# MoE token shift on one core: whole token rows gathered and laid out within SBUF, one bfloat16 token number, seven PSUM banks in turn, and the last tile in two halves

**Profile.** One profiled execution on the slowest core, in us unless ns is written; L12 is line 12 of the kernel. 1 busy time (PEld: TensorE's weight loads), 2 busy tenths in 40 slices (PEclk: granted clock), 3 DMA queues, 4 the chain that ended last, 5 costly groups with the idle time before them and its releaser, 6 DMA issues.

```text
span 890.2 us, 10818 instructions
## 1 busy us (share of the span) xinstructions
PE 881.3 (99%) x3923; PEld 725.6 (82%) x3923; DVE 732.5 (82%) x1018; ACT 417.3 (47%) x645; POOL 520.0 (58%) x470
## 2 busy tenths in 40 slices
PE   8999999999999999999999999999999999999997
PEld 5888888887888888888888888888888888888886
DVE  6876855869898989898989898989898988889862
ACT  6865656645344444344444434343535353535350
POOL 2000006677777777767676767677777677772411
PEclk9999999999999999999999999999999999999999
DMA  8675549765857585858484848485757575764521
GB/s 273 197 263 193 195 148 304 242 212 193 272 173 275 167 268 173 267 160 282 143 287 141 293 141 288 151 278 166 265 169 261 180 248 189 242 197 171 174 87 47
DMA packets 72517, 186.40 MB, mean 209 GB/s; under 512 B 10384, under 2 KB 10640, under 8 KB 72464
## 3 DMA queue, kind: packets, MB, share of 16 engines
q1 hardware_dynamic: 44672, 101.79, 35.7%
q0 software_dynamic: 27648, 83.91, 27.4%
q10 hardware_dynamic: 144, 0.00, 0.0%
HBM read 152.11 MB, written 33.55 MB: 209 GB/s over the span
## 4 chain that ended last, share of the span: by engine, by line
PE 94%; DVE 2%; DMA 2%; ACT 1%; issue 1%; POOL 0%; SPq 0%; POOLq 0%; ACTq 0%
PE acc L847 31%; PE acc L849 31%; PE acc L848 31%; DMA raw<-w_value 1%; DMA gates<-wr_raw 1%; DMA xT<-xs_t 1%; PE rt_bank L919 0%; DVE mix L701 0%; DVE xr_lo L711 0%; DVE hid L746 0%; ACT xr_hi L448 0%; DVE h_lo L750 0%; DVE wv_lo L717 0%; ACT wv_hi L470 0%; POOL out L390 0%
## 5 line engine op out<-in xcount | busy, mean ns | idle before, releaser
L383 POOL DMA_INDIRECT pair_even<-pairs,row_pair x128 | 141.6, 1106 | 163.8 <-DVE row_pair L675 125.1
L847 PE MATMUL acc<-wv_hi,h_hi 128*128 128x512 f32 x512 | 199.3, 389 | 0.8 <-DVE h_lo L750 0.8
L847 PE MATMUL acc<-xk_hi,wk_hi 128*128 128x512 f32 x512 | 199.5, 390 | 0.0
L849 PE MATMUL acc<-xk_hi,wk_lo 128*128 128x512 f32 x512 | 199.4, 389 | 0.0
L848 PE MATMUL acc<-wv_lo,h_hi 128*128 128x512 f32 x512 | 199.3, 389 | 0.0
L849 PE MATMUL acc<-wv_hi,h_lo 128*128 128x512 f32 x512 | 199.2, 389 | 0.0
L848 PE MATMUL acc<-xk_lo,wk_hi 128*128 128x512 f32 x512 | 199.2, 389 | 0.0
L482 ACT ACTIVATE hid<-acc 128x512 f32<-128x512 f32 x128 | 76.7, 599 | 260.1 <-PE acc L849 260.1
L383 POOL DMA_INDIRECT pair_odd<-pairs,row_pair x128 | 139.4, 1089 | 43.5 <-issue 38.7
L390 POOL DMA_INDIRECT out<-xrow,row_tok x64 | 85.6, 1338 | 113.2 <-DVE xrow L761 103.8
L746 DVE TENSOR_TENSOR hid<-hid 128x512 f32<-128x512 f32 x128 | 88.4, 691 | 50.7 <-ACT hid L482 49.0
(11 more groups left out here) (120 smaller groups left out, 1231.5 us busy)
## 6 DMA issues: line engine op xcount, KB each, us to landing
raw<-w_key SPq DMA_DIRECT2D x64, 512.0 KB, 4.8
raw<-w_value SPq DMA_DIRECT2D x64, 512.0 KB, 4.0
xT<-xs_t SPq DMA_DIRECT2D x13, 1026.0 KB, 7.6
gates<-gate SPq DMA_DIRECT2D x8, 1024.0 KB, 5.4
gates<-wr_raw SPq DMA_DIRECT2D x8, 1024.0 KB, 5.2
xT<-xs_t SPq DMA_DIRECT2D x11, 256.5 KB, 5.6
pair_even<-pairs,row_pair POOLq DMA_INDIRECT x128, 3.3
pair_odd<-pairs,row_pair POOLq DMA_INDIRECT x128, 3.0
```

The lines of the kernel that those rows point to most:

```text
L383: pool.indirect_dma_start(pair[e % 2][:, i, :], None, pairs, bass.IndirectOffsetOnAxis(row_pair[:, a:a + 1], 0)).then_inc(s_pair[e % 2], 16)
L847: pe.matmul(bank[:, :], hi, m_hi, start=first, stop=False)
L849: return pe.matmul(bank[:, :], lo, m_hi, start=False, stop=last)
```

**Starting point.**

| what | value |
|---|---|
| time, median of 3 runs | 890.86 us (890.31 to 891.37) |
| profiled execution: its own time, and its span | 891.91 us, 890.2 us |
| granted TensorE clock, mean | 0.999 |
| busy over the span: PE, PEld, DVE | 881.3 us (99%), 725.6 us (82%), 732.5 us (82%) |
| busy over the span: ACT, POOL | 417.3 us (47%), 520.0 us (58%) |
| first stage, 50 to 100 us | PE 50.00 us busy, DVE 37.29, ACT 33.61, DMA share 0.62, 203 GB/s |
| second stage, 550 to 640 us | PE 90.00 us busy with 399 matmuls, DVE 79.90, ACT 38.92, POOL 66.69, DMA share 0.68, 222 GB/s |
| the end, 870 to 891 us | PE 14.78 us busy, DVE 4.33, POOL 3.91, DMA share 0.13 |
| all waits of TensorE's matmuls in the span | 1.3 us for the zeros of the warm-up, then 0.8, 0.4, 0.4 and 0.3 us, once each |

**Task.**

```python
# x: (8, 1024, 512) float32, token_ids: (8, 1024), E = 16 experts, D = 512, F = 1024, C = 512 slots each
xprev = jnp.concatenate([shift_state[:, None, :], x[:, :-1]], axis=1)
dxprev = xprev - x
xk = x + dxprev * time_maa_k
xr = x + dxprev * time_maa_r
e_idx = token_ids.reshape(N) * HASH_PRIME % E
onehot = (e_idx[:, None] == jnp.arange(E)[None, :]).astype(jnp.int32)
pos = jnp.take_along_axis(jnp.cumsum(onehot, axis=0), e_idx[:, None], axis=1)[:, 0] - 1
slot = jnp.where(pos < C, e_idx * C + pos, E * C)
buf = jnp.zeros((E * C + 1, D)).at[slot].set(xk.reshape(N, D))
expert_in = buf[:E * C].reshape(E, C, D)
h = jnp.square(jax.nn.relu(jnp.einsum('ecd,edf->ecf', expert_in, w_key)))
expert_out = jnp.einsum('ecf,efd->ecd', h, w_value)
y = concatenate([expert_out.reshape(E * C, D), zeros])[slot].reshape(B, T, D)
r = jax.nn.sigmoid(jnp.einsum('btd,ed->bte', xr, w_recept))
return x + r * y
```

**Patch.**

- `gather_rows` fetches, for each tile of 128 slots, whole token rows of 4 KB (previous row and own row, interleaved by quarters) in four indirect DMAs per expert. `lay_out`, on SyncE's queue, then copies them within SBUF in 16 transfers into the one buffer `pair`, in the layout that `mix_xk` reads. The rows land in `rows_first` for the first expert and in `rows_next` for all others. `lay_out(e + 1)` stands in SyncE's order before the load of the sixth weight chunk of expert e.
- The token number of each slot is carried as one bfloat16 whose bits hold it, so `invert` has 64 moving columns instead of 128, and `spread`, its inputs (`select`, `tok_f`, the quarter) and `ident` are gone; `row_tok` comes out of the bits by a shift and an addition.
- All accumulators take seven banks in turn (`receptance_bank`, `up_bank`, `down_bank`), with the waits moved to match, and the four sigmoids of a group stand apart in ScalarE's order.
- The last row tile of the last expert is computed in two halves of 256 columns, each with its own result and scatter; the final waits stand on SyncE.

```diff
@@ -67,20 +67,32 @@
     CHUNK = F
     FPC = CHUNK // D
     NCH = KD + KF // FPC
-    N_CONST = 8
-    PE_COUNT, PE_DROP, PE_INVERT, PE_SPREAD = 12, 22, 41, 44
-    DVE_ROUTE = (6, 8, 14, 16, 18, 19, 24, 25, 26, 28, 29, 30, 32, 33, 34, 36, 37, 42, 45)
+    N_CONST = 6
+    EXP_BASE = 63
+    TOKEN_SHIFT = 23 - (J.bit_length() - 1)
+    TOKEN_BASE = EXP_BASE * J
+    PE_COUNT, PE_DROP, PE_INVERT = 12, 22, 40
+    DVE_ROUTE = (6, 8, 14, 16, 18, 19, 24, 25, 26, 28, 29, 30, 32, 33, 34, 36, 41)
     HALF = C // 2
     WARM = 8
-    SIG_AFTER = [g * KD + min(5 + g, 2 * KD - 1) for g in range(G)]
+    BANKS = 7
+    SIG_AFTER = [(KD + 1, KD + 2, KD + 3, KD + 3)] + [
+        tuple(g * KD + a for a in (KD + 2, KD + 2, KD + 3, KD + 3)) for g in range(1, G)]
     FIRST_XK = (60, 61, 62, 63)
+    LAY_OUT_FIRST = 12
     FIRST_KEY = (46, 49, 52, 55)
+    TAIL = ((0, D // 2), (D // 2, D))
     with ExitStack() as ctx:
         def sb(name, shape, dt):
...
@@ -120,7 +130,7 @@
             xr_lo = p1("xr_lo", [P, 2, KD, C], F32R)
-        pair_odd = sb("pair_odd", [P, SB, 2 * DQ], F32)
+        rows_next = sb("rows_next", [P, ST, 2 * D], F32)
         wv_hi = sb("wv_hi", [P, KF, D], F32R)
         wv_lo = sb("wv_lo", [P, KF, D], F32R)
         hid = sb("hid", [P, H_SLOTS, C], F32)
...
@@ -164,36 +175,43 @@
             empty = rt("empty", [P, E])
             empty_incl = rt("empty_incl", [P, E])
             empty_excl = rt("empty_excl", [P, E])
-            lane = rt("lane", [P, 1])
             slot_pos = rt("slot_pos", [P, ST])
-            select = rt("select", [P, Q, Q, BLOCK])
-            lane_i = rt("lane_i", [P, 1], I32)
-            quarter_i = rt("quarter_i", [P, 1], I32)
-            quarter = rt("quarter", [P, 1])
-            tok_j = rt("tok_j", [P, A])
-            tok_f = rt("tok_f", [P, A])
+            tok_i = rt("tok_i", [P, A], I32)
             zeros = rt("zeros", [P, P + C], BF16)
         id_i = wide["id_i"][:, :]
         wk_hi = sb("wk_hi", [P, KD, F], F32R)
         wk_lo = sb("wk_lo", [P, KD, F], F32R)
         xrow = sb("xrow", [P, ST, D], F32)
-        pair_even = sb("pair_even", [P, SB, 2 * DQ], F32)
+        pair = sb("pair", [P, SB, 2 * DQ], F32)
         prev_t = sb("prev_t", [P, 2, C], F32)
         cur_t = sb("cur_t", [P, 2, C], F32)
+        with ExitStack() as first:
+            rows_first = first.enter_context(nc.sbuf_tensor("rows_first", [P, ST, 2 * D], F32))
         xk_hi = sb("xk_hi", [P, KD, C], F32R)
         xk_lo = sb("xk_lo", [P, KD, C], F32R)
-        pair = [pair_even, pair_odd]
+        token_pairs = pairs.rearrange("(n q) c -> n (q c)", q=Q)
+        def token_rows(e):
+            return rows_first if e == 0 else rows_next
         group_gate = [gate, wr_raw]
-        acc = [psum(f"acc{i}") for i in range(4)]
+        acc = [psum(f"acc{i}") for i in range(BANKS)]
         rt_bank = psum("rt_bank")
         count_ps = rt_bank[:, 0:2 * E]
         drop_ps = rt_bank[:, 2 * E:2 * E + 1]
-        inv_ps = rt_bank[:, P:P + 2 * A]
-        tok_ps = rt_bank[:, 2 * P:2 * P + Q * A]
+        inv_ps = rt_bank[:, P:P + A]
+        def receptance_bank(g, t):
+            return acc[(g * ST + t) % BANKS]
+        def up_bank(e, m):
+            return acc[(G * ST + e * (KF + ST) + m) % BANKS]
+        def down_bank(e, t):
+            return up_bank(e, KF + t)
         s_ids = sem("s_ids")
         s_maak = sem("s_maak")
...
@@ -298,6 +314,17 @@
             def load_w_recept(k):
                 sp.dma_start(wr_raw[:, k, :], w_recept_t[k * P:(k + 1) * P, :]).then_inc(s_wrec[k], 16)
+            def lay_out(e):
+                if e > 0:
+                    sp.wait_ge(s_block, 2 * KD * e)
+                for t in range(ST):
+                    sp.wait_ge(s_fetch[t], 16 * (e + 1))
+                for b in range(Q):
+                    for q in range(Q):
+                        sp.dma_start(pair[q * BLOCK:(q + 1) * BLOCK, b:SB:Q, :],
+                                     token_rows(e)[b * BLOCK:(b + 1) * BLOCK, :,
+                                                   q * 2 * DQ:(q + 1) * 2 * DQ]).then_inc(s_pair, 16)
             sp.dma_start(xT[:, 0, 0, 0:1 + HALF], xs_t[0:P, 0:1 + HALF]).then_inc(s_x_left, 16)
             load_w_recept(0)
             load_group(0, 0)
...
@@ -319,18 +346,23 @@
                 for c in range(KD):
                     if FIRST_KEY[c] // KD == g:
                         load_weight(RAW_SLOTS + c)
+                if g == LAY_OUT_FIRST:
+                    lay_out(0)
                 store_gates(g)
+            lay_out(1)
             for n in range(RAW_SLOTS + KD, E * NCH):
+                if n % NCH == RAW_SLOTS + 2 and n > NCH:
+                    if n // NCH + 1 < E:
+                        lay_out(n // NCH + 1)
                 load_weight(n)
+            for t in range(ST - 1):
+                sp.wait_ge(s_scat[t], 16 * E)
+            sp.wait_ge(s_scat[ST - 1], 16 * (E - 1 + len(TAIL)))
         @block.gpsimd
         def _(pool):
             small_ints = {"allow_small_or_imprecise_dtypes": True}
-            pool.memset(ident[:, :], 0.0).then_inc(s_zero, 1)
-            pool.wait_ge(s_zero, 1)
-            pool.affine_select(out=ident[:, :], in_=ident[:, :], compare_op=ALU.not_equal, fill=1.0,
-                               base=0, pattern=[[-1, P]], channel_multiplier=1).then_inc(s_ident, 1)
             pool.iota(residue[:, :], [[unhash, E]], base=0, channel_multiplier=0).then_inc(s_table, 1)
             pool.wait_ge(s_maar, 16)
             pool.tensor_scalar(keep_r[:, :], maar[:, :], -1.0, 1.0, ALU.mult, ALU.add).then_inc(s_keep, 1)
...
@@ -375,14 +404,13 @@
                     pool.wait_ge(s_res, (e - 1) * ST + t + 1)
                 gather(gates, e, t, row_tok, gate[:, t, :], s_gat[t])
-            def gather_pairs(e):
-                if e >= 2:
-                    pool.wait_ge(s_block, 2 * KD * (e - 1))
-                for i in range(SB):
-                    a = e * SB + i
-                    pool.indirect_dma_start(pair[e % 2][:, i, :], None, pairs,
-                                            bass.IndirectOffsetOnAxis(row_pair[:, a:a + 1], 0)).then_inc(
-                                                s_pair[e % 2], 16)
+            def gather_rows(e):
+                if e == 1:
+                    pool.wait_ge(s_mix, G * KD)
+                if e > 0:
+                    pool.wait_ge(s_pair, 16 * SB * e)
+                for t in range(ST):
+                    gather(token_pairs, e, t, row_tok, token_rows(e)[:, t, :], s_fetch[t])
             def scatter(e, t):
                 a = e * ST + t
...
@@ -390,20 +418,32 @@
                 pool.indirect_dma_start(out, bass.IndirectOffsetOnAxis(row_tok[:, a:a + 1], 0),
                                         xrow[:, t, :], None).then_inc(s_scat[t], 16)
+            def scatter_tail(part):
+                lo, hi = TAIL[part]
+                t = ST - 1
+                a = E * ST - 1
+                pool.wait_ge(s_res, E * ST + part)
+                pool.indirect_dma_start(out, bass.IndirectOffsetOnAxis(row_tok[:, a:a + 1], 0),
+                                        xrow[:, t, lo:hi], None,
+                                        element_offset=lo).then_inc(s_scat[t], 16)
             pool.wait_ge(s_rows, 1)
-            gather_pairs(0)
+            gather_rows(0)
             for t in range(ST):
                 gather_cur(0, t)
-            pool.wait_ge(s_mix, G * KD)
-            gather_pairs(1)
+            gather_rows(1)
             for b in range(2):
                 pool.wait_ge(s_store[b], 16 * (G // 2))
             for t in range(ST):
                 gather_gate(0, t)
             for e in range(E):
                 if e + 2 < E:
-                    gather_pairs(e + 2)
+                    gather_rows(e + 2)
                 for t in range(ST):
+                    if e + 1 == E and t + 1 == ST:
+                        for part in range(len(TAIL)):
+                            scatter_tail(part)
+                        continue
                     scatter(e, t)
                     if e + 1 < E:
                         gather_gate(e + 1, t)
...
@@ -415,8 +455,6 @@
                     pool.drain()
-            for t in range(ST):
-                pool.wait_ge(s_scat[t], 16 * E)
         def weight_dst(n, key, value):
             c = n % NCH
...
@@ -447,14 +485,13 @@
                     act.wait_ge(s_R, ST * (g - 1))
                 act.copy(xr_hi[:, g % 2, k, :], mix[:, n % MIX_SLOTS, :]).then_inc(s_rhi, 1)
-            def sigmoids(g):
-                for t in range(ST):
-                    act.wait_ge(s_R, g * ST + t + 1)
-                    if g == 1 and t == 0:
-                        act.wait_ge(s_wrlo, KD)
-                    if g > 1:
-                        act.wait_ge(s_store[g % 2], 16 * (g // 2))
-                    act.activation(group_gate[g % 2][:, t, :], acc[t][:, :], ACT.Sigmoid).then_inc(s_sig, 1)
+            def sigmoid(g, t):
```

(143 more changed lines are left out.)

3 lines of the change are left out of this document (removed).

**Forecast.** The prediction took TensorE to bound the kernel nearly everywhere; gains of 0.95, 0.2, 0.4 and 0.5 us less 0.3 made 1.75 us, hence 889.1 us, between 887.7 and 892.5 us.

**After the run.** Run time went up by 10.7%.

The changed kernel took 987.49 us in the median of 10 runs (979.43 to 991.08), the kernel before 890.98 us (890.31 to 891.74): a ratio of 1.1074, 95% interval 1.1042 to 1.1106. It is 96.5 us slower. The profiled execution took 983.95 us.

What follows compares the result with a forecast made beforehand.

Steps and rivals of the forecast that it cites:

- TensorE bounds the kernel, so the work taken off GpSimd pays nothing.: Nearly everywhere, 94% of the ending chain is TensorE's; relieving GpSimd and small DMA packets acts where nothing waits.
- The layout's danger: `lay_out` ahead of value weights in SyncE's order adds 2 MB per expert, an estimated 12% more at the same rate.
- The prediction's sum: Whole kernel: 0.95 + 0.2 + 0.4 + 0.5 - 0.3 = 1.75 us won, hence 889.1 us.
- The way to the other side: Late layout, VectorE stands at first transpose, TensorE held about 0.3 us for 15 experts: 893.6 us; chance of slower 0.19.
- about 20 us: Time remaining for the layout's buffer, which was filled two experts ahead before the change.
- The small terms: Gains of 0.95 us (`spread`), 0.2 (`invert`), 0.4 (sigmoid wait), 0.5 (halved end), less 0.3 for the last tile's matmuls.
- `spread` is gone: Removing the eight passes of `spread` takes about 0.95 us from TensorE.
- `invert` was undersized: Halving the moving columns of its 64 matmuls saves 0.2 us, since small matmuls go by their weight load.
- The last tile's halves: Halved vector operations at the end save at most 0.72 us, likelier 0.5; 48 matmuls of 256 columns give back 0.3.
- The 0.4 us of the seven banks: With seven banks TensorE's one wait for a sigmoid goes, saving 0.4 us.

**Why the prediction was wrong.**

**The main cause.** The change lost 96.5 us because its layout of the token rows within SBUF is cut into 16 transfers per expert, each from one block of 32 partitions to another (four of the 16 stay in their block), on the queue that also brings the weights. Issuing them takes SyncE 12 to 15 us per expert, and three value loads stand behind them. With one straight copy of the same 2 MB in the same place the kernel took 893.97 us. With 1 KB pieces over all partitions it took 892.39 us in four transfers and 935.94 us in sixteen. (These straight copies leave the rows in the wrong places: they price the layout and can't take its place.) So 43.6 us hang on the number of transfers and 51.6 us on their narrow form. Pieces of 1 KB cost no more than pieces of 16 KB, and the bytes cost nothing that shows when one or four straight copies carry them. But number and bytes act together: with 16 narrow transfers of 64-byte pieces, a sixteenth of the bytes, the kernel took 907.49 us. Whether the narrow form costs by its 32 partitions or by going across blocks is open.

**"TensorE bounds the kernel, so the work taken off GpSimd pays nothing."** Right: GpSimd's busy time fell from 520.0 to 298.3 us and bought nothing.

**The layout's danger, the step that failed.** The prediction's sum, 1.75 us won, has no term for the layout. Its text priced it by its bytes ("an estimated 12% more at the same rate") and left the number of transfers out; measured, the layout's form costs 93.5 us (987.49 against 893.97 us with one copy). It did name the right place, ahead of the value weights. What it didn't do is multiply: 16 issues at the 0.34 to 0.37 us that a weight load's issue takes in the median before would be up to 5.9 us even at that price; they came to 0.62 us in the median and up to 2.3 us, 12 to 15 us per expert. The value loads then leave together (three from 592.60 us on, the first landing 7.75 us later), where before they left one by one over 16 us. With the three value loads moved to ScalarE's queue 949.57 us were left, so 38 us were the place in the queue. The larger rest goes with the DMA engines: the layout cost 121 us of all 16 engines' time, against 73 to 80 us for the same bytes in straight copies, and a value load from ScalarE's queue took 8.5 us to land where those ahead of the layout took 3.8. The step from engine time to lost time is argued and not isolated.

**The way to the other side.** The prediction's rival was a late layout with VectorE standing at the first transpose, which would hold TensorE for 0.3 us for each of 15 experts. That stand never comes: no trace has VectorE waiting for `pair`, and the "about 20 us" that were to remain are 24 us from the issue of the one copy to the next transpose. The trace has the stand elsewhere: VectorE waits for the value weights' high part (99.4 us in 36 places over the span, 12.5 before), and TensorE for `h_lo`, 54.9 us in 30 places, which is 3.7 us for each of 15 experts and not 0.3. And a wait costs more than itself: the granted clock's mean fell from 0.999 to 0.957, and 38.7 us of the 92.0 are TensorE's own busy time, stretched by it. (The span is that of the profiled execution, 890.2 us before and 982.2 us after.)

**The small terms.** `spread` is gone, as counted. `invert` was undersized: with half the moving columns its 64 matmuls start in 1.9 us instead of 3.6, so the weight load did not bound them and 1.7 us came back, not 0.2. The last tile's halves went as counted: 0.12 us for a matmul of 256 columns, vector operations of 0.48 and 0.42 us instead of 0.75 and 0.69, so 0.54 us saved where 0.5 were expected. The 0.4 us of the seven banks was wrong in sign: with the banks, the sigmoids apart and the halves alone the kernel took 895.67 us, 1.0043 of the time before (1.0026 to 1.0059). The 0.4 us wait itself is gone, but the last four sigmoids start at 188.6 instead of 184.5 us, the last gate store leaves later, and TensorE waits 2.8 and 1.4 us at the change of stages, with a fall of the clock to 0.59 for 4 us. The kernels with one and with four straight copies have the same two waits (3.0 and 2.9 us, and 1.4 us in both) and stay 2.8 and 1.7 us above the one before. So the sum of 1.75 us won would not have come out with a layout as cheap as theirs either. Which of the three parts delays the sigmoids was not taken apart; their new place in ScalarE's order is the likely one.

The Trainium skill, page "DMA: Bandwidth & Descriptors", section "Why small descriptors are slow (HBM only)", holds that copies within SBUF don't suffer from small packets; the run with four transfers of 1 KB pieces, 892.39 us (one run) against 893.97 us with pieces of 16 KB, agrees. Its page "SBUF — State Buffer", section "Door 1: The DMA port swizzle", holds that DMA bandwidth goes by how many of the 16 SBUF ports the partitions reach, and 32 neighbouring ones reach 8 by its formula. The 256 GB/s beside the narrow layout and the 308 GB/s beside the sixteen wide copies agree in direction; no run here varied the partitions alone.

**What to carry to other kernels.**

Before a transfer is put on the queue that brings the weights, count the transfers and not only the bytes: 16 times 0.6 us is 10 us in which nothing behind them leaves, and one straight copy of the same bytes cost nothing that showed (it leaves the rows where they don't belong, so the cheap form of this layout is still to be found). Read what stands behind it in that queue, when it leaves now and when it is wanted. A re-layout that cuts across blocks of 32 partitions is the form to be suspicious of, and a wait of 2 us on TensorE is to be priced with the clock that it loses.

**What the runs showed of the hardware.**

- Sixteen SBUF transfers of 128 pieces between blocks of 32 partitions took 10.3 to 11.5 us to issue with pieces of 64 bytes and 12.1 to 15.4 us with pieces of 1 KB; straight over 128 partitions, with pieces of 1 KB, 11.0 to 11.9 us. Four of 512 pieces took 3.3 to 5.2 us, with a median of 1.06 us for one. For the same 2,048 pieces few transfers cost less than many.
- DMA engines at a busy share of 0.94 to 1.02 moved between 256 and 350 GB/s in three stretches of 15 us, which differ in the form of the layout and in the weight loads beside it. Over the whole span the same 33.5 MB took 121 us of all 16 engines between blocks of 32 partitions, and 73 to 80 us straight over 128, in one, four or sixteen transfers.
- bfloat16 matmuls with 128x128 weights started every 30 ns with 64 moving columns and every 57 ns with 128, so their weight load did not set the pace. I had taken the float32 passes' 0.115 us as a sign that it did.
